# Dense attention: mask rows copied into PSUM by ScalarE instead of added by identity matmuls, and another table of heads per step

## The chip, the cores and the metric

The kernel runs on one core of a Trainium2 chip. The time is device microseconds of one execution. A core has five engines with programs of their own: PE (TensorE), DVE (VectorE), ACT (ScalarE), POOL (GpSimd) and SP (SyncE, which here only issues DMAs). They meet through semaphores, and each engine starts its instructions in the order of its program.

## What is computed

Two attention layers and two expert mixtures follow each other on the same 8 batches of 256 tokens, width 256. The change touches the first layer alone, a cross attention with 16 heads of 16 channels:

```
def _L0_xattn_ref(q, k, v, mask, Wq, bq, Wk, bk, Wv, bv, Wo, bo):
    qh, kh, vh = proj(q, Wq, bq), proj(k, Wk, bk), proj(v, Wv, bv)
    score = jnp.einsum('bhnd,bhmd->bhnm', qh, kh)
    score = jnp.where(mask, jnp.float32(-1000000000.0), score)
    attn = jax.nn.softmax(score, axis=-1)
    x = jnp.einsum('bhnm,bhmd->bhnd', attn, vh)
    return x.transpose(0, 2, 1, 3).reshape(B, N, D) @ Wo.T + bo
...
x = x + _L0_xattn_ref(_layernorm(x), ctx_1024, ctx_1024, mask, ...)
```

## The kernel before

**Two score passes.** Each head's scores are made twice. The first pass (`scores_q`, queries on partitions) is only for the row maximum: two matmuls of 256 columns, one for each half of the queries, write a bank of PSUM (`ps_s`, two banks, taken in turn), and behind each of them a second matmul of the identity with the rows of `floor` (a large negative number where a key is masked, zero elsewhere) is accumulated onto it (line 894). DVE's `maximum` (line 719) reduces the bank to one number for each query. The second pass (`scores_k`, keys on partitions) has the negated maximum as extra contraction rows, so what it writes can go straight to the exponential: ACT's Exp (line 644) into one of 8 buffers `pt`, then POOL multiplies by the 0/1 mask (line 478), then PE's `outputs` multiplies by the values and by ones (line 941) for four heads at a time; DVE divides (`normalise`), PE projects (`project_out`), DVE adds to x (`residual`).

**Three batches at once.** The loop `steps` goes over batches i, two to a turn, with the first two and the last two written out. Batch i has 16 steps, one head each. At step n PE issues, in this order, `scores_q` for the heads of batch i+1 that the table gives (`AHEAD[n]`, made from `number`), then `scores_k` of head n of batch i, then what the step carries: transposes of batch i+2 (step 0), its query projection (1), its key projection (4), the values of batch i+1 (6), `outputs` (3, for the batch before, and 7, 12, 15), the output projection of batch i-1 (8) and the turn of the maxima (10). DVE and ACT walk the same steps. On DVE, step 4 has its maxima, then `normalise` of batch i-1, then two steps of splitting queries into bf16 parts (`q_rest`, `q_low`); step 5 splits keys (`k_rest`), step 7 has `k_low` and the values' bias (`v_out`), step 9 `residual`. On ACT the step's Exp comes first and behind it copies and casts of batch i+2: x and context (step 0), the mask counts (1), the high part of queries (2), at step 4 two DMA issues, the keys' bias, the high part of keys and the middle part of queries, at step 7 the middle part of keys.

**What waits for what.** `scores_q` of head k waits for the maximum of head k-2 (its bank), for heads 0 and 8 also for the DMAs that stack the parts of queries and keys (`stack`). `scores_k` of head n waits for Exp n-2, and for head 0 also for the maxima's DMA (`max_rows`). Batches 0 to 6 look ahead to the maxima of another batch; batches 0 to 5 also prepare one. Ahead of the loop, PE makes the maxima of batch 0, head after head. SP's program holds, for each batch: the load of the context, 12 stack DMAs, the store of the parts (after `k_low`), 12 stack DMAs, `max_rows`.

Of the kernel before, what the change touches and what calls it, by code (L numbers as in the profile page):

```python
# [17 lines left out]
F32 = mybir.dt.float32  # L18
# [8 lines left out]
P = 128  # L27
# [77 lines left out]
def setup(nc, c, ins):  # L105

    with ExitStack() as st:
# [6 lines left out]
        bo_part = st.enter_context(nc.sbuf_tensor("bo_part", [1, 3, D], BF16))  # L114
        bo_rest = st.enter_context(nc.sbuf_tensor("bo_rest", [1, D], F32))
        one, less = (st.enter_context(nc.sbuf_tensor(n, [P, 1], F32)) for n in ("one", "less"))
        unseen = st.enter_context(nc.sbuf_tensor("unseen", [1, B * S], BF16))
# [6 lines left out]
        @block.sync  # L124
        def _(sp):
            for n in range(8):
                src = ins[f"L{n // 4}_xattn_{names[n % 4]}"]
                sp.dma_start(raw[n][:, :, :], src.rearrange("(t p) d -> p t d", p=P)).then_inc(s["raw"], 16)
            for dst, name in ((c.bq, "bq"), (c.bk, "bk")):
                for t in range(KT):  # L130
                    sp.dma_start(dst[:, t:t + 1], ins[f"L0_xattn_{name}"][t * P:(t + 1) * P].rearrange("(p o) -> p o", o=1)
                                 ).then_inc(s["bias"], 16)
            for dst, name in ((c.bv, "bv"), (c.bo, "bo")):
                sp.dma_start(dst[:, :], ins[f"L0_xattn_{name}"].partition_broadcast(P)).then_inc(s["bias"], 16)
            sp.wait_ge(s["bo_step"], 5)
            sp.dma_start(c.bo3[:, :], bo_part[:, :, :]).then_inc(s["bo_out"], 16)
            sp.wait_ge(s["unseen"], 1)
            sp.dma_start(c.unseen_dram.rearrange("(o b) k -> o (b k)", o=1), unseen[:, :]).then_inc(s["unseen_out"], 16)
            sp.wait_ge(s["unseen_out"], 16)
            sp.wait_ge(s["bias"], 6 * 16)  # L140
            sp.wait_ge(s["bo_out"], 16)
# [154 lines left out]
def attention(nc, c, ins, layer):  # L296
# [9 lines left out]
    with ExitStack() as st:  # L306
# [29 lines left out]
        else:  # L336
            rec = sb("rec", [P, S], F32)
            counts = [sb(f"counts{p}", [P, KT * S], I32) for p in range(2)]
            fall = mp[32:33, 0, :]
            names += " counts"  # L340
        s = sems(nc, f"a{layer}", names)
# [7 lines left out]

        number = (2, 2, 1, 0, 2, 0, 2, 2, 3, 2) if sparse else (4, 2, 0, 2, 3, 0, 2, 0, 2, 1)  # L350
        AHEAD = [range(sum(number[:n]), sum(number[:n + 1])) for n in range(H)]
# [41 lines left out]
        def _(sp):  # L393
# [31 lines left out]
            def max_rows(b, p):  # L425
# [4 lines left out]
                for a, (split, at) in enumerate((("m_step", step), ("m_parts", ready))):  # L430
                    row = SROWS + a * NC
                    sp.wait_ge(s[split], at)
                    sp.dma_start(qs[p][row:row + NC, :, :], mp[0:NC * H, a, :]).then_inc(s["m_rows"], 16)

            for b in range(2):
                load(b, b)
            sp.wait_ge(s["mark"], 3 if sparse else 2)
            for p in range(2):
# [8 lines left out]
            store_parts(1)  # L447
            stack(1, 1, 0)
            max_rows(0, 0)
            for i, p, has_max, has_prep in steps(sp):  # L450
# [7 lines left out]
                if has_max:  # L458
                    max_rows(i + 1, 1 - p)


# [71 lines left out]
        def _(act):  # L533
# [85 lines left out]
            def count_in(b, p):  # L619
                if later(b, 2):  # L620
                    act.wait_ge(s["p"], H * (b - 1))
                nc.scalar.copy(counts[p][:, :], c.allowed[:, bass.ds(b, 1), :].rearrange("p o q -> p (o q)")).then_inc(s["counts"], 1)

            def fall_in(b, p):

# [5 lines left out]
            if not sparse:  # L631
                fall_in(0, 0)
                fall_in(1, 1)
                count_in(0, 0)
            if sparse:
                act.wait_ge(s["cst"], 2)
                act.wait_ge(s["times"], 2)
                v_out(0, 0)
            for i, p, has_max, has_prep in steps(act):
                for n in range(H):  # L640
                    act.wait_ge(s["st_ps"], H * i + n + 1)
                    if later(i) or n >= PB:
                        act.wait_ge(s["o_ps"], ROUNDS * i + n // 4 - 1)
                    nc.scalar.activation(pt[:, n % PB, :], ps_st[:, n % 2, :], ACT.Exp).then_inc(s["p" if sparse else "exp"], 1)  # L644
                    if n == TURN_X and has_prep:
                        x_out(i + 2)
# [20 lines left out]
                if has_prep and not sparse:  # L667
                    fall_in(i + 2, p)
            if sparse:
                round_out(B - 1, ROUNDS - 1)  # L670
# [164 lines left out]
        def _(pe):  # L835
# [46 lines left out]
            def scores_q(b, p, n):  # L882
# [5 lines left out]
                if later(b) or n >= 2:  # L888
                    pe.wait_ge(s["max"], H * b + n - 1)
                for t in range(QT):  # L890
                    op = nc.tensor.matmul(ps_s[:, n % 2, t * S:(t + 1) * S], qs[p][0:SROWS, head(n), t * P:(t + 1) * P],  # L891
                                          ks[p][0:SROWS, head(n), :], start=True, stop=sparse)
                    if not sparse:
                        op = nc.tensor.matmul(ps_s[:, n % 2, t * S:(t + 1) * S], c.identb[:, :],  # L894
                                              c.floor[:, bass.ds(QT * b + t, 1), :].rearrange("p o k -> p (o k)"), start=False, stop=True)
                op.then_inc(s["s_ps"], 1)

            def max_turn(b):
# [46 lines left out]
            def project_out(b, p, t, qf_count):  # L945
# [10 lines left out]
                if t == QT - 1:  # L956
                    op.then_inc(s["y_ps"], 1)

            for b in range(2):
                turn_x(b)  # L960
# [638 lines left out]
def program(nc, ins, out):  # L1599
# [4 lines left out]
    with ExitStack() as st:  # L1604
# [8 lines left out]
        c.bq, c.bk = sb("bq", [P, KT]), sb("bk", [P, KT])  # L1613
        c.bv, c.bo = sb("bv", [P, D]), sb("bo", [P, D])
        c.ident = sb("ident", [P, P])
# [32 lines left out]
```

## Time and profile before

| | |
|---|---|
| median of 3 runs | 1041.41 us (1040.78 to 1047.7) |
| profiled execution | 1043.9 us |
| its span | 1042.1 us, so 1.8 us lie around it |
| PE, DVE, ACT, POOL busy over the span | 835.8, 647.5, 444.5, 418.4 us |
| mean granted clock of TensorE | 0.895 of full |

The span is one execution from the first to the last instruction. The dense attention takes the stretch from 41 us to about 328 us; the steady part of it, batches 1 to 5, begins at 120.38 us. Busy time of PE counts overlapping matmuls once; a matmul's row gives its whole duration, while the next may start earlier. In a timeline, an entry in brackets is the time for which the engine sat idle before the row, and what released it.

### The profile page before, as it was taken

How to read it: one execution, taken by the hardware profiler on the slowest of the kernel's cores; microseconds unless marked ns; L12 is line 12 of the kernel's file. 1: busy time of each engine (PE TensorE's matmuls, PEld its weight loads, DVE VectorE, ACT ScalarE, POOL GpSimd, SP SyncE). 2: the span in 40 equal slices, each digit the busy share in tenths (PEclk: the TensorE clock that was granted, in tenths of full speed). 3: DMA queues.
4: the chain of work that ended last, by engine and by line, in shares of the span. 5: the costliest groups of instructions: out<-in, count | busy, mean ns of one | idle time of the engine just before them, and what ended most of it. 6: DMA issues, size and time to landing. Idle time of an engine off the chain costs nothing. (4 is left out here: it accounts for less than half of the span.)

```text
span 1042.1 us, 19888 instructions
## 1 busy us (share of the span) xinstructions
PE 835.8 (80%) x6410; PEld 630.2 (60%) x6411; DVE 647.5 (62%) x1339; ACT 444.5 (43%) x727; POOL 418.4 (40%) x407
## 2 busy tenths in 40 slices
PE   1678899999985679999635789999885739999964
PEld 1445565666543679999522556666543729999941
DVE  4466688777744622222154579999986666656648
ACT  4333344544342244444122556666652215555520
POOL 1003666666783022232122255555454015555520
PEclk9788899999998579999957889999997559999987
DMA  6044454345510211111225654455410312222244
GB/s 191 23 132 118 88 143 123 115 117 121 122 47 26 76 36 37 36 40 27 69 58 146 144 125 138 131 130 143 134 44 15 119 21 67 68 73 68 70 131 142
DMA packets 128014, 95.23 MB, mean 91 GB/s; under 512 B 16168, under 2 KB 120907, under 8 KB 127820
## 3 DMA queue, kind: packets, MB, share of 16 engines
q1 hardware_dynamic: 104044, 57.57, 21.7%
q10 hardware_dynamic: 18336, 21.56, 6.4%
q0 software_dynamic: 5568, 15.25, 4.9%
q8 instruction: 37, 0.61, 0.3%
q14 instruction: 29, 0.24, 0.1%
HBM read 67.01 MB, written 26.50 MB: 90 GB/s over the span
## 5 line engine op out<-in xcount | busy, mean ns | idle before, releaser
L644 ACT ACTIVATE a_pt<-ps 128x512 f32<-128x512 f32 x256 | 145.0, 599 | 195.4 <-PE ps L914 178.3
L478 POOL TENSOR_TENSOR a_pt<-a_pt,a_counts 128x512 int32<-128x512 int32 x128 | 163.8, 1305 | 113.8 <-ACT a_pt L644 113.2
L719 DVE TENSOR_REDUCE a_m<-ps 128x2 f32<-128x512 f32 (+1 forms) x256 | 164.7, 680 | 71.7 <-PE ps L891 40.8
L1537 PE MATMUL ps<-f_xsT,f_w 128*128 128x128 f32 x1232 | 150.0, 278 | 0.0
L1537 PEld LDWEIGHTS ps<-f_xsT,f_w 128*128 128x128 f32 x1232 | 145.5, 195 | 0.1
L1567 PE MATMUL ps<-w,f_hT 128*128 x616 | 142.9, 380 | 2.2 <-DVE f_y L1396 1.4
L891 PE MATMUL ps<-a_ks,a_qs 96*128 96x256 bf16 x512 | 113.1, 290 | 34.4 <-DVE a_m L719 18.9
L1191 POOL DMA_INDIRECT results<-f_y,f_target x58 | 58.8, 1014 | 161.7 <-DVE f_y L1398 104.3
L1567 PEld LDWEIGHTS ps<-w,f_hT 128*128 128x128 f32 x616 | 112.6, 190 | 16.0 <-issue 3.0
L1369 DVE TENSOR_TENSOR f_hT<-ps,f_b 128x512 f32<-128x512 f32 (+1 forms) x58 | 50.2, 866 | 110.0 <-PE ps L1537 109.0
L748 DVE RECIPROCAL a_sums<-a_sums 128x128 f32<-128x128 f32 x128 | 112.8, 919 | 5.8 <-ACT a_out L598 5.8
L914 PE MATMUL ps<-a_qs,a_ks 99*128 99x256 bf16 (+1 forms) x512 | 95.7, 279 | 15.1 <-ACT a_pt L644 10.4
L1176 POOL DMA_INDIRECT f_xs<-normed,f_source x58 | 59.2, 1021 | 102.6 <-DVE f_source L1362 80.4
L891 PEld LDWEIGHTS ps<-a_ks,a_qs 96*128 96x128 bf16 x512 | 46.7, 101 | 84.3 <-DVE a_m L719 49.2
L1221 ACT COPY f_w<-w 128x1024 f32 (+1 forms) x58 | 76.7, 1325 | 26.7 <-issue 16.6
L1232 ACT ACTIVATE f_hT<-f_hT 128x512 f32<-128x512 f32 (+1 forms) x58 | 44.7, 770 | 87.9 <-DVE f_hT L1369 87.9
L914 PEld LDWEIGHTS ps<-a_qs,a_ks 99*128 99x128 bf16 (+1 forms) x512 | 44.9, 99 | 49.8 <-ACT a_pt L644 22.5
L941 PE MATMUL ps<-a_pt,a_vz 128*32 128x256 f32 x1024 | 70.4, 394 | 5.4 <-POOL a_pt L478 4.1
L941 PE MATMUL ps<-a_pt,den_ones 128*32 128x256 f32 x1024 | 69.7, 391 | 0.0
L894 PE MATMUL ps<-floor,identb 128*128 128x256 bf16 (+1 forms) x256 | 65.2, 284 | 0.0
L486 POOL TENSOR_TENSOR a_sums<-a_sums,a_times 128x256 f32<-128x256 f32 x32 | 23.3, 727 | 93.4 <-DVE a_sums L748 93.1
L941 PEld LDWEIGHTS ps<-a_pt,den_ones 128*32 128x32 f32 x1024 | 34.4, 113 | 23.4 <-issue 2.4
(234 smaller groups left out, 1222.2 us busy)
## 6 DMA issues: line engine op xcount, KB each, us to landing
w<-in_L_ffn_W ACTq DMA_DIRECT2D x32, 512.0 KB, 4.2
parts<-a_parts SPq DMA_DIRECT2D x32, 384.0 KB, 3.0
a_qs<-parts SPq DMA_DIRECT2D x192, 64.0 KB, 2.9
a_ks<-parts SPq DMA_DIRECT2D x192, 64.0 KB, 2.8
a_ctx<-in_ctx SPq DMA_DIRECT2D x16, 256.0 KB, 3.4
normed<-f_xn SPq DMA_DIRECT2D x8, 512.0 KB, 3.0
x<-in_x ACTq DMA_DIRECT2D x1, 2048.0 KB, 17.6
w<-results SPq DMA_DIRECT2D x4, 512.0 KB, 6.2
```

Of the source, the lines that this page charges most:

```text
L478: nc.gpsimd.tensor_tensor(bits, bits, counts[p][:, :], ALU.mult).then_inc(s["p"], 1)
L644: nc.scalar.activation(pt[:, n % PB, :], ps_st[:, n % 2, :], ACT.Exp).then_inc(s["p" if sparse else "exp"], 1)
L719: nc.vector.tensor_reduce(dst, src, AX.X, ALU.max).then_inc(s["max"], 1)
L748: nc.vector.reciprocal(quarter, quarter).then_inc(s["rec"], 1)
L891: op = nc.tensor.matmul(ps_s[:, n % 2, t * S:(t + 1) * S], qs[p][0:SROWS, head(n), t * P:(t + 1) * P], ks[p][0:SROWS, head(n), :], start=T ...
L894: op = nc.tensor.matmul(ps_s[:, n % 2, t * S:(t + 1) * S], c.identb[:, :], c.floor[:, bass.ds(QT * b + t, 1), :].rearrange("p o k -> p (o ...
L914: op = nc.tensor.matmul(ps_st[:, n % 2, t * S:(t + 1) * S], ks[p][0:KROWS, head(n), t * P:(t + 1) * P], qs[p][0:KROWS, head(n), :], start= ...
L941: op = nc.tensor.matmul(out, lhs, rhs, start=start, stop=stop, tile_position=(0, 32 * g), skip_group_check=not sparse)
L1176: nc.gpsimd.indirect_dma_start(out=xs[q][:, :], out_offset=None, in_=xn_dram[:, :], in_offset=bass.IndirectOffsetOnAxis(ap=source[:, j:j + ...
L1221: nc.scalar.copy(w1[p][:, :], c.w1[:, bass.ds(e * (KT * F), KT * F)]).then_inc(s["w1"], 1)
L1537: op = nc.tensor.matmul(ps_h[p][:, f * P:(f + 1) * P], w1[p][:, k * F + f * P:k * F + (f + 1) * P], xsT[p][:, k, :], start=k == 0, stop=k ...
L1567: op = nc.tensor.matmul(ps_y, hT[p][:, f, :], c.w2[:, bass.ds(e * (FT * D) + f * D, D)], start=f == 0, stop=f == FT - 1)
```

## The change

The identity matmuls go. Instead SP copies a batch's mask rows from `floor` into a buffer `fl`, ACT copies `fl` into the head's bank of `ps_s` (`fill`), and the two `scores_q` matmuls are issued without clearing, so that they accumulate onto what the fill wrote. PE writes both banks once at the start (`prime`), so that they are in the accumulating state. A fill waits for the maximum of head k-2, `scores_q` waits for the fill. On ACT, the fills of `AHEAD[n+1]` stand right behind Exp n; those of `AHEAD[0]` stand at the end of the batch before. `fl` is one buffer: its DMA waits until all 16 fills of a batch are done, and stands on SP behind `max_rows`. The table of heads per step becomes 2, 2, 1, 2, 2, 1, 2, 1, 2, 1. The output bias is held on one partition instead of 128.

```
-        number = (2, 2, 1, 0, 2, 0, 2, 2, 3, 2) if sparse else (4, 2, 0, 2, 3, 0, 2, 0, 2, 1)
+        number = (2, 2, 1, 0, 2, 0, 2, 2, 3, 2) if sparse else (2, 2, 1, 2, 2, 1, 2, 1, 2, 1)
...
+            def floor_in(b):
+                filled, = counts(H * b)
+                if later(b):
+                    sp.wait_ge(s["fill"], filled)
+                sp.dma_start(fl[:, :], c.floor[:, bass.ds(QT * b, QT), :].rearrange("p t k -> p (t k)")).then_inc(s["fl"], 16)
...
                 if has_max:
                     max_rows(i + 1, 1 - p)
+                if has_prep and not sparse:
+                    floor_in(i + 2)
...
+            def fill(b, n):
+                if n == 0:
+                    act.wait_ge(s["fl"], 16 * (b + 1))
+                if not (isinstance(b, int) and b == 0 and n < 2):
+                    act.wait_ge(s["max"], H * b + n - 1)
+                nc.scalar.copy(ps_s[:, n % 2, :], fl[:, :]).then_inc(s["fill"], 1)
...
+                act.wait_ge(s["primed"], 1)
+                for n in range(H):
+                    fill(0, n)
+                for n in AHEAD[0]:
+                    fill(1, n)
...
                     nc.scalar.activation(pt[:, n % PB, :], ps_st[:, n % 2, :], ACT.Exp).then_inc(s["p" if sparse else "exp"], 1)
+                    if not sparse and has_max and n + 1 < len(AHEAD):
+                        for k in AHEAD[n + 1]:
+                            fill(i + 1, k)
...
                 if has_prep and not sparse:
                     fall_in(i + 2, p)
+                    for n in AHEAD[0]:
+                        fill(i + 2, n)
...
                 if later(b) or n >= 2:
                     pe.wait_ge(s["max"], H * b + n - 1)
+                if not sparse:
+                    pe.wait_ge(s["fill"], H * b + n + 1)
                 for t in range(QT):
                     op = nc.tensor.matmul(ps_s[:, n % 2, t * S:(t + 1) * S], qs[p][0:SROWS, head(n), t * P:(t + 1) * P],
-                                          ks[p][0:SROWS, head(n), :], start=True, stop=sparse)
-                    if not sparse:
-                        op = nc.tensor.matmul(ps_s[:, n % 2, t * S:(t + 1) * S], c.identb[:, :],
-                                              c.floor[:, bass.ds(QT * b + t, 1), :].rearrange("p o k -> p (o k)"), start=False, stop=True)
+                                          ks[p][0:SROWS, head(n), :], start=sparse, stop=True, skip_group_check=not sparse)
                 op.then_inc(s["s_ps"], 1)
+
+            def prime():
+                for n in range(2):
+                    op = nc.tensor.matmul(ps_s[:, n, :], c.identb[:, :], c.floor[:, 0:QT, :].rearrange("p t k -> p (t k)"),
+                                          start=True, stop=True)
+                op.then_inc(s["primed"], 1)
```

On ACT, batch 1, steps 0 to 3 of the kernel before (`a_pt` are the exponentials, `a_xT`, `a_cT`, `a_counts` and `a_parts` the preparation):

```order
L644 ACTIVATE a_pt<-ps 128x512
L538 COPY a_xT<-ps 128x512
L544 COPY a_cT<-ps 128x512
L644 ACTIVATE a_pt<-ps 128x512
L622 CAST a_counts<-allowed 128x512
L644 ACTIVATE a_pt<-ps 128x512
L567 CAST a_parts<-a_qf 128x512
L644 ACTIVATE a_pt<-ps 128x512 x2
```

and of the change (line 645 is the fill, line 672 the exponential):

```order
L672 ACTIVATE a_pt<-ps 128x512
L645 CAST ps<-a_fl 128x512 x2
L552 COPY a_xT<-ps 128x512
L558 COPY a_cT<-ps 128x512
L672 ACTIVATE a_pt<-ps 128x512
L645 CAST ps<-a_fl 128x512
L636 CAST a_counts<-allowed 128x512
L672 ACTIVATE a_pt<-ps 128x512
L645 CAST ps<-a_fl 128x512 x2
L581 CAST a_parts<-a_qf 128x512
L672 ACTIVATE a_pt<-ps 128x512
L645 CAST ps<-a_fl 128x512 x2
```

One or two fills now stand between every two of the first ten exponentials, ahead of the step's other work.

On DVE, batch 1, the maxima (`a_m`) of steps 3 and 4 and what follows them up to the maxima of steps 8 and 9, before:

```order
L719 TENSOR_REDUCE a_m<-ps 128x2 x5
L737 RECIPROCAL a_rec<-ps 128x256
L741 TENSOR_TENSOR a_oT<-ps,a_rec 128x256
L383 TENSOR_TENSOR a_qf<-a_qf,a_parts 128x512
L389 TENSOR_TENSOR a_parts<-a_qf,a_parts 128x512
L383 TENSOR_TENSOR a_kf<-a_kf,a_parts 128x512
L719 TENSOR_REDUCE a_m<-ps 128x2 x2
L389 TENSOR_TENSOR a_parts<-a_kf,a_parts 128x512
L699 TENSOR_TENSOR a_vz<-ps,bv 128x8x16 x4
L719 TENSOR_REDUCE a_m<-ps 128x2 x3
```

and of the change:

```order
L752 TENSOR_REDUCE a_m<-ps 128x2 x4
L770 RECIPROCAL a_rec<-ps 128x256
L774 TENSOR_TENSOR a_oT<-ps,a_rec 128x256
L385 TENSOR_TENSOR a_qf<-a_qf,a_parts 128x512
L391 TENSOR_TENSOR a_parts<-a_qf,a_parts 128x512
L752 TENSOR_REDUCE a_m<-ps 128x2
L385 TENSOR_TENSOR a_kf<-a_kf,a_parts 128x512
L752 TENSOR_REDUCE a_m<-ps 128x2 x3
L391 TENSOR_TENSOR a_parts<-a_kf,a_parts 128x512
L732 TENSOR_TENSOR a_vz<-ps,bv 128x8x16 x4
L752 TENSOR_REDUCE a_m<-ps 128x2 x3
```

The maximum of head 9 has moved from before `normalise` to behind `q_low`, and those of heads 10 to 12 all stand between `k_rest` and `k_low`.

On SP, the end of batch 1, before (the store of parts, the stack of batch 3, the maxima's rows):

```order
L411 DMA parts<-a_parts 128x6x256 x2
L422 DMA a_qs<-parts 16x8x256 x6
L422 DMA a_ks<-parts 16x8x256 x6
L433 DMA a_qs<-a_mp 1x16x256 x2
```

and of the change:

```order
L413 DMA parts<-a_parts 128x6x256 x2
L424 DMA a_qs<-parts 16x8x256 x6
L424 DMA a_ks<-parts 16x8x256 x6
L435 DMA a_qs<-a_mp 1x16x256 x2
L441 DMA a_fl<-floor 128x512
```

The mask rows' DMA is the last of the batch.

## Rows read from the trace of the kernel before

**Rows 1.** Windows: busy time of each engine, granted clock, DMA share, in two batches

```profile
151.58:182.78 31.20, 28.76 (x270) 18.98 (x269) 25.29 (x38) 13.71 (x26) 20.66 (x16) 1.00 0.48 120
...
275.81:299.50 23.69, 22.45 (x230) 13.71 (x230) 15.35 (x26) 9.43 (x18) 17.89 (x15) 1.00 0.25 61
```

**Rows 2.** Windows: batch 3 cut at scores_k of head 4 and of head 9

```profile
core 0: us, PE busy (x) PEld busy (x) DVE busy (x) ACT busy (x) POOL busy (x), PEclk, DMA share, GB/s
182.28:191.44 9.16, 8.82 (x86) 6.61 (x84) 5.46 (x10) 4.38 (x8) 5.10 (x4) 1.00 0.21 59
191.44:203.02 11.58, 11.43 (x90) 8.04 (x88) 10.68 (x16) 5.47 (x10) 6.81 (x5) 1.00 0.47 149
203.02:213.47 10.45, 8.57 (x99) 4.33 (x97) 8.75 (x14) 3.85 (x7) 8.76 (x7) 1.00 0.46 125
```

**Rows 3.** Timeline of PE in batch 3: start, us, line, what, [idle before <-releaser]

```profile
189.58 0.28 PE L891 MATMUL ps<-a_ks,a_qs 96*128 96x256 bf16 x1
189.70 0.28 PE L894 MATMUL ps<-floor,identb 128*128 x1
...
191.44 0.38 PE L914 MATMUL ps<-a_qs,a_ks 99*128 99x256 bf16 x2
191.66 1.89 PE L862 MATMUL ps<-a_cT,wT 128*128 128x256 f32 x8
...
209.25 1.05 PE L941 MATMUL ps<-a_pt,den_ones 128*32 128x256 f32 x16
210.76 0.28 PE L891 MATMUL ps<-a_ks,a_qs 96*128 96x256 bf16 x1 [0.46 <-DMA a_ks<-parts]
...
213.47 0.38 PE L914 MATMUL ps<-a_qs,a_ks 99*128 99x256 bf16 x2
```

**Rows 4.** Timeline of ACT in batch 3, steps 0 and 4

```profile
182.78 0.60 ACT L644 ACTIVATE a_pt<-ps 128x512 f32<-128x512 f32 x1 [4.90 <-PE ps L914]
183.27 0.58 ACT L538 COPY a_xT<-ps 128x512 f32<-128x512 f32 x1
...
193.59 0.84 ACT L560 ACTIVATE a_kf<-ps,bk 128x256 f32<-128x256 f32 x2 [1.13 <-PE ps L862]
...
195.09 0.62 ACT L571 CAST a_parts<-a_qf 128x512 bf16<-128x512 f32 x1
195.61 1.08 ACT L644 ACTIVATE a_pt<-ps 128x512 f32<-128x512 f32 x2
```

**Rows 5.** Timeline of DVE in batch 3, steps 4 to 8

```profile
190.24 2.10 DVE L719 TENSOR_REDUCE a_m<-ps 128x2 f32<-128x512 f32 x3 [1.54 <-PE ps L894]
192.25 1.75 DVE L737 RECIPROCAL a_rec<-ps 128x256 f32<-128x256 f32 x1
...
194.37 0.68 DVE L383 TENSOR_TENSOR a_qf<-a_qf,a_parts 128x512 f32<-128x512 f32 x1
195.81 0.69 DVE L389 TENSOR_TENSOR a_parts<-a_qf,a_parts 128x512 bf16<-128x512 f32 x1 [0.75 <-ACT a_parts L571]
196.42 1.77 DVE L383 TENSOR_TENSOR a_kf<-a_kf,a_parts 128x512 f32<-128x512 f32 x1
...
199.31 1.79 DVE L389 TENSOR_TENSOR a_parts<-a_kf,a_parts 128x512 bf16<-128x512 f32 x1
201.02 0.87 DVE L699 TENSOR_TENSOR a_vz<-ps,bv 128x128 f32<-128x128 f32 x4
```

**Rows 6.** Timeline of SP in batch 3: the last issue of the batch

```profile
208.91 1.18 SPq L433 DMA_DIRECT2D a_qs<-a_mp  x2
```

**Rows 7.** DMA issues of batch 3: KB each, median us to landing

```profile
a_qs<-parts SPq DMA_DIRECT2D x13, 64.0 KB, 3.0
a_ks<-parts SPq DMA_DIRECT2D x12, 64.0 KB, 2.6
...
a_ks<-unseen_keys ACTq DMA_DIRECT2D x1, 8.0 KB, 2.3
```

**Rows 8.** Windows: 6.8 us of batch 0, behind 2.27 us without matmuls

```profile
106.64:113.46 6.82, 6.78 (x47) 2.91 (x48) 2.10 (x4) 1.68 (x3) 3.74 (x3) 0.51 0.90 155
```

**Rows 9.** Timeline of PE where it sat idle for over 2 us

```profile
83.24 0.37 PE L891 MATMUL ps<-a_ks,a_qs 96*128 96x256 bf16 x1 [2.93 <-issue]
...
106.68 0.39 PE L891 MATMUL ps<-a_ks,a_qs 96*128 96x256 bf16 x1 [2.27 <-DVE a_m L719]
...
321.33 1.79 PE L941 MATMUL ps<-a_pt,a_vz 128*32 128x256 f32 x16 [2.90 <-POOL a_pt L478]
```

More of the change, by code:

```diff
@@ L115, in setup @@
         bo_rest = st.enter_context(nc.sbuf_tensor("bo_rest", [1, D], F32))
+        c.bo = st.enter_context(nc.sbuf_tensor("bo", [1, D], F32))
         one, less = (st.enter_context(nc.sbuf_tensor(n, [P, 1], F32)) for n in ("one", "less"))
@@ L133, in _ @@
             for dst, name in ((c.bv, "bv"), (c.bo, "bo")):
-                sp.dma_start(dst[:, :], ins[f"L0_xattn_{name}"].partition_broadcast(P)).then_inc(s["bias"], 16)
+                sp.dma_start(dst[:, :], ins[f"L0_xattn_{name}"].partition_broadcast(dst.shape[0])).then_inc(s["bias"], 16)
             sp.wait_ge(s["bo_step"], 5)
@@ L339, in attention @@
             fall = mp[32:33, 0, :]
-            names += " counts"
+            names += " counts primed fill fl"
+            fl = sb("fl", [P, QT * S], BF16)
         s = sems(nc, f"a{layer}", names)
@@ L433, in max_rows @@
                     sp.dma_start(qs[p][row:row + NC, :, :], mp[0:NC * H, a, :]).then_inc(s["m_rows"], 16)
+            def floor_in(b):
[3 more added lines that the diff above has]
+                sp.dma_start(fl[:, :], c.floor[:, bass.ds(QT * b, QT), :].rearrange("p t k -> p (t k)")).then_inc(s["fl"], 16)
             for b in range(2):
                 load(b, b)
+            if not sparse:
+                floor_in(0)
             sp.wait_ge(s["mark"], 3 if sparse else 2)
@@ L448, in _ @@
             stack(1, 1, 0)
+            if not sparse:
+                floor_in(1)
             max_rows(0, 0)
@@ L889, in scores_q @@
                     pe.wait_ge(s["max"], H * b + n - 1)
+                if not sparse:
+                    pe.wait_ge(s["fill"], H * b + n + 1)
                 for t in range(QT):
                     op = nc.tensor.matmul(ps_s[:, n % 2, t * S:(t + 1) * S], qs[p][0:SROWS, head(n), t * P:(t + 1) * P],
-                                          ks[p][0:SROWS, head(n), :], start=True, stop=sparse)
-                    if not sparse:
-                        op = nc.tensor.matmul(ps_s[:, n % 2, t * S:(t + 1) * S], c.identb[:, :],
-                                              c.floor[:, bass.ds(QT * b + t, 1), :].rearrange("p o k -> p (o k)"), start=False, stop=True)
+                                          ks[p][0:SROWS, head(n), :], start=sparse, stop=True, skip_group_check=not sparse)
                 op.then_inc(s["s_ps"], 1)
+            def prime():
[3 more added lines that the diff above has]
+                op.then_inc(s["primed"], 1)
             def max_turn(b):
@@ L957, in project_out @@
                     op.then_inc(s["y_ps"], 1)
+            if not sparse:
+                prime()
             for b in range(2):
@@ L1613, in program @@
         c.bq, c.bk = sb("bq", [P, KT]), sb("bk", [P, KT])
-        c.bv, c.bo = sb("bv", [P, D]), sb("bo", [P, D])
+        c.bv = sb("bv", [P, D])
         c.ident = sb("ident", [P, P])
```

## The prediction

> **What bounds the kernel now.** I read the windows of whole batches first, then the windows of one batch cut at two landmarks, then the timelines of PE, ACT, DVE and SP inside it. In the steady batches PE is busy for 28.8 of 31.2 us, DVE for 25.3, POOL for 20.7, ACT for 13.7, at the full granted clock [rows 1]. So PE looks like the bound and ACT like the place with room: this is what the change trades on. Cut into three, the batch shows where that holds. From head 0 to head 4 of `scores_k` (9.16 us) and from head 4 to head 9 (11.58 us) PE is nearly full, but in the second stretch DVE is busy for 10.68 us as well; in the third (10.45 us) PE has gaps [rows 2]. The reader should see two engines at their limit in the second stretch, and that PE hides it only because its work does not wait for the other's one step later: `scores_q` of several heads are queued early, and `scores_k` n waits for Exp n-2.
>
> **What is removed.** An identity matmul costs PE the distance to the next start, 0.12 us [rows 3], not its duration of 0.28. 256 of them are 31 us, 3.8 us in a batch. This is the most that PE can give back. The new table also leaves two heads, not four, ahead of `scores_k` 0, where PE now spends 210.76 to 213.47, 2.7 us [rows 3].
>
> **What is added.** A fill is a 128x512 copy on ACT from SBUF to PSUM, which no row shows. PSUM to SBUF took 0.58, SBUF to SBUF 0.62, and the next instruction starts 0.5 after a copy's or Exp's start [rows 4]. I take 0.6 to the end and 0.5 to the next start, as the forms have the same size; 0.4 (half of the 0.84 for two half-size pieces [rows 4]) and 0.8 are my bounds. About ten fills of a batch lie in series, so 0.1 us is 1 us in a batch, and the bounds are worth 14 us either way over seven batches. [...] No row of this kernel shows ScalarE writing PSUM, so the sum goes by the rows above.
>
> **The new ring.** The fills of step n+1 stand behind Exp n, `scores_q` waits for them, and PE's `scores_k` n+1 stands behind `scores_q`. So Exp n+1 now waits for Exp n by way of ACT and PE: pair of matmuls 0.38 [rows 3], 0.1 to ACT (182.66 to 182.78 [rows 2, 4]), 0.5 to the fill, 0.6 for it (0.5 more for a second one), 0.1 back, 0.22 for the `scores_q` pair: 1.9 us for a step with one fill, 2.4 with two. Nine steps (four and five of them) make 19.6 us, no less than the 20.7 us that heads 0 to 9 take now [rows 2], and all other work that lies in the ring comes on top. I follow one batch from t = 0, the issue of `scores_k` 4.
>
> *Head 4 to head 9.* On DVE, maxima 7 and 8 run to 1.4 (0.70 each), `normalise` takes 2.1 to 3.5, `q_rest` 0.68 to 4.2 [rows 5]. The cast on ACT that waits for it starts at 4.3 instead of 195.09, or 3.65 [rows 4]; `q_low` starts at 5.0, and only 0.6 later [rows 5] maximum 9, which used to be ahead of all this. It ends at 6.35. Exp 5 was at 4.8, but behind it fill 11 waits for maximum 9 until 6.45, and Exp 6 is queued behind the fill on ACT and behind `scores_q` 11 on PE: 7.85, where it now starts at 4.7. Then `k_rest` (1.77 [rows 5]) delays maximum 10 to 8.8, with it fill 12 to 8.9, `scores_k` 7 to 9.8 and Exp 7 to 10.3. Fills 13 and 14 hold the cast that `k_low` needs until 11.8 to 12.4; `k_low` ends at 14.2 (1.7), `v_out` at 15.0 (0.87), maximum 13 at 15.7, fill 15 at 16.4, and `scores_k` 9 is issued at 16.7. Before: 11.6. Price 5.1 us.
>
> *Head 9 to head 0 of the next batch.* From the end of `k_low` (201.02) to the end of the maxima's DMA issue (210.09) SP needs 9.1 us [rows 5, 6], mostly the stack DMAs, one after the other. The mask rows' DMA is issued behind them: 23.3. It moves 128 KB; 64 KB land after 2.6 to 3.0 us, 8 KB after 2.3 [rows 7]. I take 2.8, bounds 2.3 and 4: it lands at 26.1. Fills 0 and 1 follow to 27.3, `scores_k` 0 at 27.6, 10.9 after head 9. Before: 10.45; so the 2 us that the shorter queue of heads saves are spent on waiting for this DMA. Price 0.5 us. "DMA: Bandwidth & Descriptors" of the Trainium skill (section "Anatomy of one DMA — SWDGE (gpsimd) path") fits 2.0 us and the bytes at 436 GB/s, for another issuing path: an estimate of 2.3 us here, 0.5 us less in a batch. The 64 KB rows lie above that fit, so 2.8 stays.
>
> *Head 0 to head 4.* Exp 0 at 0.5, fills 2 and 3 at 1.0 and 1.5, and only then the copies of x and context, to 3.1; Exp 1 and the query projection (1.8; its like is 1.89 to the last result [rows 3]) wait for these. `scores_q` 4 lies behind the projection, `scores_k` 2 at 5.2; two fills and a ring to `scores_k` 3 at 7.65; `outputs`, twice 0.9 (1.05 with the tail [rows 3]), and two pairs: `scores_k` 4 at 10.1. Before: 9.16. Price 0.9 us.
>
> Together 37.7 instead of 31.2 us, 6.5 in a batch. Batches 1 to 5: 32.5. Batch 0 has no `normalise` and no `outputs` of an earlier batch in it: 4. Batch 6 prepares nothing, so DVE holds few fills: I take 5, between 3 and 6.5. The maxima of batch 0: the fill adds 0.6 to a cycle of two heads, 4.8 us over eight, of which the 2.93 us that PE then waits [rows 9] covers most: 2, bounds 0 and 5. Sum 43.5 us. The single DMAs at the start, `prime` and the smaller bias fall into waits there: nothing, at most 1 us if that cover is gone.
>
> **The clock.** Three times the rows show PE without work for 2.3 to 2.9 us [rows 9]; behind the one in batch 0 the granted clock is 0.51, that is 1.2 of 2.4 GHz, for 6.8 us [rows 8], and after the last one 16 matmuls of `outputs` take 1.79 us for 1.05 of their like [rows 3, 9]. By the schedule above PE stands still for about 3.6 us ahead of `scores_q` 10 and for 2.5 ahead of head 0 in every batch, where the batches now keep the full clock [rows 1]. At half clock the values' projection takes 3.5 for 1.8, which pushes maximum 12 and all behind it by 1.7; behind the other gap the query projection does the like. Both in full would be 3.7 us in a batch; partly filling the gaps, I take 2: 14 us over seven batches. Bounds 0 and 26.
>
> Sum: 43.5 + 14 = 57.5 us on the profiled 1043.9, which stands 2.5 above the median of 1041.4: **1099 us**.
>
> **Rivals.** (1) *The ring without the clock*: waits as above, but PE's work so spread that the clock stays: 1041.4 + 43.5 = 1085. For it: half-clock stretches end where PE has work again, as in batch 0 [rows 8]; against: the clock row and the long matmuls behind the gaps [rows 8, 9]. (2) *PE was the bound*: the fills slip into ACT's 17 us of idle time a batch, PE gains some 3.3 of the 3.8 us a batch, over seven batches 23 us: 1018. It needs fills that are issued a step ahead; it decides as soon as a fill does not stand behind the Exp whose successor waits for it. In the printed order it does. (3) *Even*: the ring alone (19.6 for 20.7), the shorter head of a batch (2 us), against the DVE waits at half of my price and the late DMA: within 5 us of 1041. (4) *Worse*: both half-clock stretches in full (12 more), a landing of 4 us (7) and a fill of 0.8 us (14): 1132.
>
> **Numbers.** Chances: the forecast 0.50, (1) 0.25, (3) 0.09, (2) 0.09, (4) 0.07. The forecast's own range, with the fill's bounds, is 1080 to 1118. From 1042 to 1122 I leave out (2), about half of (3) and most of (4), under 0.2. About 1% is what a measurement can tell here: faster by over 1% 0.09, within it 0.08, slower 0.83.
>
> **What would show it.** Right: a batch of 37 to 40 us; ACT's fills with idle time in front released by DVE maxima, above all at heads 11, 12 and 15; Exp's wait released by `scores_k` at 1.9 to 2.4 us a step; head 0 released by way of a fill that the mask rows' DMA released; PE below 26 us busy at full clock, and stretches at half. Wrong: batches of 28 us with PE still full (rival 2), or fills far from 0.6 us.

## The result, and the profile after

The changed kernel takes 1093.73 us (median of 4 runs, 1091.29 to 1100.14), the kernel before beside it 1042.09 us: a ratio of 1.0484, 95% interval 1.0439 to 1.0529. It is slower by 4.8%; the text ahead forecast 1099 us. The profiled execution took 1092.18 us, its span is 1090.4 us where it was 1042.1, and the mean granted clock is 0.868 where it was 0.895. The ratios, here and below, leave out slow executions; there was one, of 2808.7 us, with the mask rows early and one gap filled.

First the costliest groups of the page after (line, engine, operation, out<-in, count | busy us, mean ns | idle us ahead, mostly released by):

```profile
L752 DVE TENSOR_REDUCE a_m<-ps 128x2 f32<-128x512 f32 (+1 forms) x256 | 164.7, 681 | 127.9 <-PE ps L927 126.4
...
L927 PE MATMUL ps<-a_ks,a_qs 96*128 96x256 bf16 x512 | 103.3, 306 | 80.2 <-ACT ps L645 59.5
...
L645 ACT CAST ps<-a_fl 128x512 f32<-128x512 bf16 x128 | 72.9, 590 | 30.6 <-DVE a_m L752 15.4
```

A fill (line 645) takes 0.59 us. The score matmuls (line 927) now stand idle for 80 us in all, 59.5 of them until a fill ends, and the maxima (line 752) wait for the scores in turn. The windows show the batch that starts at 164.17, cut at Exp 0, 4 and 9, and then batches 0 and 6 (us, busy us and count of each engine, granted clock, DMA share, GB/s):

```profile
core 0: us, PE busy (x) PEld busy (x) DVE busy (x) ACT busy (x) POOL busy (x), PEclk, DMA share, GB/s
164.17:174.28 10.11, 7.85 (x71) 4.95 (x69) 4.89 (x9) 7.86 (x15) 5.08 (x4) 1.00 0.47 58
174.28:191.52 17.24, 13.61 (x84) 8.74 (x82) 10.70 (x19) 9.15 (x18) 6.42 (x5) 0.80 0.39 113
191.52:202.16 10.64, 7.38 (x89) 3.57 (x88) 8.39 (x12) 4.95 (x10) 8.77 (x7) 1.00 0.59 133
...
86.06:127.31 41.25, 30.44 (x196) 18.59 (x195) 19.69 (x32) 22.06 (x41) 20.16 (x16) 0.74 0.38 102
...
315.82:348.62 32.80, 24.60 (x210) 13.06 (x210) 16.91 (x29) 16.79 (x31) 18.36 (x16) 0.84 0.15 48
```

Against [rows 2] the middle stretch grew most, from 11.58 to 17.24 us, and it is the one at a reduced clock (0.80). PE is busy for 28.8 of 38.0 us, where it was 28.8 of 31.2 [rows 1]: the identity matmuls are gone, but a part of the rest runs at half clock, and there are gaps in it. Batches 1 to 5 take 36.7 to 39.2 us, batch 0 took 32.92 and takes 41.25, batch 6 takes 32.80 where it took 23.69 [rows 1]. Added up the seven batches grew by 50.5 us, and the work ahead of the first exponential shrank by 1.4.

PE's timeline shows the two places where it stands still in the batch of the windows (start, us, line, what, [idle before <-releaser]):

```profile
179.55 0.61 PE L927 MATMUL ps<-a_ks,a_qs 96*128 96x256 bf16 x2 [3.13 <-ACT ps L645]
180.58 0.61 PE L927 MATMUL ps<-a_ks,a_qs 96*128 96x256 bf16 x2 [0.43 <-ACT ps L645]
...
181.41 3.62 PE L911 MATMUL ps<-wT,a_cT 128*128 128x256 f32 x8
...
200.60 0.91 PE L927 MATMUL ps<-a_ks,a_qs 96*128 96x256 bf16 x4 [2.23 <-ACT ps L645]
```

Ahead of `scores_q` 10 PE is idle for 3.13 us; behind it the values' projection takes 3.62 us, where eight matmuls of that size took 1.89 [rows 3]. Ahead of head 0 of the next batch it is idle for 2.23. DVE's and ACT's timelines show what the first gap waits for:

```profile
178.61 0.69 DVE L391 TENSOR_TENSOR a_parts<-a_qf,a_parts 128x512 bf16<-128x512 f32 x1 [0.75 <-ACT a_parts L585]
179.22 0.68 DVE L752 TENSOR_REDUCE a_m<-ps 128x2 f32<-128x512 f32 x1
179.82 1.15 DVE L385 TENSOR_TENSOR a_kf<-a_kf,a_parts 128x512 f32<-128x512 f32 x1
180.90 1.28 DVE L752 TENSOR_REDUCE a_m<-ps 128x2 f32<-128x512 f32 x2
...
188.10 0.69 DVE L391 TENSOR_TENSOR a_parts<-a_kf,a_parts 128x512 bf16<-128x512 f32 x1 [1.91 <-ACT a_parts L585]
```

```profile
177.89 0.62 ACT L585 CAST a_parts<-a_qf 128x512 bf16<-128x512 f32 x1 [0.39 <-DVE a_qf L385]
178.41 0.59 ACT L672 ACTIVATE a_pt<-ps 128x512 f32<-128x512 f32 x1
178.90 0.59 ACT L645 CAST ps<-a_fl 128x512 f32<-128x512 bf16 x1
179.94 0.59 ACT L645 CAST ps<-a_fl 128x512 f32<-128x512 bf16 x1 [0.45 <-DVE a_m L752]
...
199.96 1.11 ACT L645 CAST ps<-a_fl 128x512 f32<-128x512 bf16 x2 [2.81 <-DMA a_fl<-floor]
```

The gap ends with fill 10 (178.90). That stands behind Exp 5 (178.41), and Exp 5 behind the cast at 177.89, which waits for `q_rest` on DVE. Maximum 9 starts at 179.22, behind `q_low`, as the prediction placed it; fill 11 (179.94) is released by it, and holds `scores_q` 11 until 180.58. The last row answers for the second gap: fills 0 and 1 of the next batch wait 2.81 us for the mask rows. The DMA issues from 90 to 340 us give their landing (count, KB each, median us):

```profile
a_fl<-floor SPq DMA_DIRECT2D x6, 128.0 KB, 2.7
```

So far the trace tells the story of the prediction. Which part of the change each wait belongs to it does not tell: the fills and the new table came together.

### The profile page after: what moved, and what is told of

Same layout as the page of the kernel before. It is cut to its first block and busy times, and to the rows that moved or that the text cites. A ratio compares the mean times of both kernels' runs of the same rounds, so it can differ in the third digit from the quotient of the medians.

```text
span 1090.4 us, 19620 instructions
## 1 busy us (share of the span) xinstructions
PE 836.4 (77%) x6155; PEld 615.1 (56%) x6157; DVE 637.3 (58%) x1339; ACT 511.5 (47%) x855; POOL 416.2 (38%) x407
## 5 line engine op out<-in xcount | busy, mean ns | idle before, releaser
L492 POOL TENSOR_TENSOR a_pt<-a_pt,a_counts 128x512 int32<-128x512 int32 x128 | 161.5, 1280 | 167.9 <-ACT a_pt L672 167.9
L927 PE MATMUL ps<-a_ks,a_qs 96*128 96x256 bf16 x512 | 103.3, 306 | 80.2 <-ACT ps L645 59.5
L927 PEld LDWEIGHTS ps<-a_ks,a_qs 96*128 96x128 bf16 x512 | 40.4, 102 | 141.8 <-DVE a_m L752 48.6
L954 PE MATMUL ps<-a_qs,a_ks 99*128 99x256 bf16 (+1 forms) x512 | 99.5, 287 | 16.1 <-ACT a_pt L672 10.4
L1263 ACT COPY f_w<-w 128x1024 f32 (+1 forms) x58 | 76.6, 1325 | 26.7 <-issue 16.7
L645 ACT CAST ps<-a_fl 128x512 f32<-128x512 bf16 x128 | 72.9, 590 | 30.6 <-DVE a_m L752 15.4
```

What stands on the lines that cost most here:

```text
L492: nc.gpsimd.tensor_tensor(bits, bits, counts[p][:, :], ALU.mult).then_inc(s["p"], 1)
L645: nc.scalar.copy(ps_s[:, n % 2, :], fl[:, :]).then_inc(s["fill"], 1)
L954: op = nc.tensor.matmul(ps_st[:, n % 2, t * S:(t + 1) * S], ks[p][0:KROWS, head(n), t * P:(t + 1) * P], qs[p][0:KROWS, head(n), :], start= ...
L1263: nc.scalar.copy(w1[p][:, :], c.w1[:, bass.ds(e * (KT * F), KT * F)]).then_inc(s["w1"], 1)
```

## The experiments

Each group of runs had the kernel before beside it on the same chip (medians of 1043.4 to 1046.3 us), so I compare ratios to it; 1% is 10.4 us, and the differences below are worked out that way.

| kernel | ratio to before, 95% | us over before |
|---|---|---|
| changed kernel, again | 1.0496 (1.0467 to 1.0524) | +51.8 |
| new table alone | 1.0130 (1.0111 to 1.0149) | +13.6 |
| new table alone, one gap filled | 1.0077 (1.0050 to 1.0104) | +8.0 |
| fills with the old table | 1.0551 (1.0516 to 1.0586) | +57.5 |
| no mask in the scores, old table | 0.9899 (0.9878 to 0.9919) | -10.5 |
| same, idle matmuls in step 0 | 0.9881 (0.9846 to 0.9916) | -12.4 |
| no mask in the scores, new table | 1.0055 (1.0036 to 1.0074) | +5.7 |
| changed, mask rows issued early | 1.0380 (1.0357 to 1.0403) | +39.7 |
| changed, two gaps filled | 1.0353 (1.0315 to 1.0392) | +36.9 |
| changed, rows early and one gap filled | 1.0305 (1.0258 to 1.0352) | +31.8 |
| changed, fills ahead of Exp | 1.0432 (1.0393 to 1.0472) | +45.1 |
| changed, two gaps filled, fills doubled | 1.0962 (1.0930 to 1.0994) | +100.4 |

The changed kernel was run once more for these differences:

> The changed kernel itself, beside the other kernels of this stage, so that differences to it can be taken on one chip: 1094 us, 1.048 times the kernel before.

It came to 1096.09 us, 1.0496 times the kernel before.

**The table or the fills.** The two halves of the change were run apart. The table alone:

```diff
-        number = (2, 2, 1, 0, 2, 0, 2, 2, 3, 2) if sparse else (4, 2, 0, 2, 3, 0, 2, 0, 2, 1)
+        number = (2, 2, 1, 0, 2, 0, 2, 2, 3, 2) if sparse else (2, 2, 1, 2, 2, 1, 2, 1, 2, 1)
```

> The kernel before, with the new table of heads alone: the identity matmuls stay and ScalarE copies nothing. The main theory puts the loss on the copies (a ring through ScalarE, and mask rows that land late), not on the table: 1045 us, between 1030 and 1060, with batches of 31 to 32 us as before. The rival, by which the even spread itself puts maxima behind VectorE's k_rest and k_low and costs the 5 us between heads 4 and 9: 1075 us or more, with batches of 36.

It took 1060.14 us, 0.1 us past the upper end of what I gave the main theory, and half-way to the rival. The three stretches of one batch, again cut at Exp 0, 4 and 9, then PE and DVE in the middle one:

```profile
183.68:192.99 9.31, 9.01 (x85) 6.87 (x86) 5.96 (x12) 4.49 (x9) 6.30 (x5) 1.00 0.24 65
192.99:209.51 16.52, 13.88 (x98) 9.46 (x96) 11.06 (x19) 5.46 (x10) 6.42 (x5) 0.90 0.42 127
209.51:217.72 8.21, 7.24 (x88) 3.52 (x86) 6.75 (x10) 3.85 (x8) 7.53 (x7) 1.00 0.37 106
```

```profile
195.19 0.27 PE L891 MATMUL ps<-a_ks,a_qs 96*128 96x256 bf16 x1
...
198.44 0.28 PE L891 MATMUL ps<-a_ks,a_qs 96*128 96x256 bf16 x1 [2.64 <-DVE a_m L719]
...
199.11 2.86 PE L878 MATMUL ps<-wT,a_cT 128*128 128x256 f32 x8
```

```profile
197.08 0.69 DVE L389 TENSOR_TENSOR a_parts<-a_qf,a_parts 128x512 bf16<-128x512 f32 x1 [0.75 <-ACT a_parts L571]
197.69 0.68 DVE L719 TENSOR_REDUCE a_m<-ps 128x2 f32<-128x512 f32 x1
198.29 1.15 DVE L383 TENSOR_TENSOR a_kf<-a_kf,a_parts 128x512 f32<-128x512 f32 x1
```

This kernel has not one fill in it, and yet the middle stretch takes 16.52 us, with a gap in PE nearly as long (2.64 us), the same maximum between `q_low` and `k_rest`, and a slow projection behind the gap. One head differs: here `scores_q` 10 is issued at 195.19, and it is `scores_q` 11 that waits, for maximum 9, which frees its bank; in the changed kernel PE stops a head earlier, at fill 10. 4.9 of the 5.7 us by which the changed kernel's middle stretch grew come with the table alone. The last stretch pays 2.2 of them back (8.21 for 10.45 [rows 2]), the shorter queue of heads that the prediction named. The other half, the fills with the old table:

> The changed kernel with the old table (4, 2, 0, 2, 3, 0, 2, 0, 2, 1). The main theory: a step with 3 or 4 heads goes through two buffers with a copy, a score and a maximum each, one after the other, so head 0 of a batch waits for the mask rows and then for two heads more, about 2.5 us a batch later, and the other steps win a part of that back: 1100 us, between 1085 and 1120. The rival (the table is the cause, the copies cost nothing): 1042 us.

1104.64 us, as expected: +57.5 us. The two halves alone make 71 us and together 51.8: with fills the even spread is worth 5.7 us (the two intervals just overlap), without them it costs 13.6.

**What the identity matmuls had cost.** From the kernel before only the second matmul of each pair was taken out:

```diff
-                                          ks[p][0:SROWS, head(n), :], start=True, stop=sparse)
-                    if not sparse:
-                        op = nc.tensor.matmul(ps_s[:, n % 2, t * S:(t + 1) * S], c.identb[:, :],
-                                              c.floor[:, bass.ds(QT * b + t, 1), :].rearrange("p o k -> p (o k)"), start=False, stop=True)
+                                          ks[p][0:SROWS, head(n), :], start=True, stop=True)
```

> The kernel before without its identity matmuls and with no copies in their place; the mask is left out of the maximum pass (the maximum is taken over all keys, the weights are still masked). It is what the change would be if the copies were free. If PE's work was the bound, all 31 us of the removed matmuls come off: 1011 us, between 1005 and 1018. The main theory has only the stretches where PE is the last to end bound by it, and VectorE's maxima and the ring of scores and exponentials elsewhere: 1030 us, between 1020 and 1040. If PE was nowhere the bound: 1042 us.

1036.89 us: 10.5 of 31 us come off, against rival 2 of the prediction. Batches 2 and 3 are as long as before, 31.19 us, while batch 1, at the full clock, takes 30.14. The stretches of batch 3 show why:

```profile
178.87:187.99 9.12, 8.55 (x71) 6.29 (x70) 4.99 (x10) 4.59 (x9) 5.09 (x4) 0.85 0.21 58
187.99:199.34 11.35, 10.65 (x80) 6.90 (x78) 10.56 (x16) 5.47 (x11) 6.91 (x5) 1.00 0.51 157
199.34:210.06 10.72, 8.15 (x90) 3.96 (x89) 9.19 (x14) 3.85 (x7) 8.76 (x7) 0.95 0.49 135
```

The granted clock has fallen to 0.85 in the first (0.83 to 0.87 in batches 2 to 4), behind a last stretch in which PE has more pauses than before; in the middle DVE is busy for 10.56 of 11.35 us and little is to be had. Five idle matmuls between the second and third score of step 0 test this:

```diff
                         for k in AHEAD[n]:
                             scores_q(i + 1, 1 - p, k)
+                            if not sparse and later(i) and n == 0 and k == 1:
+                                pe.wait_ge(s["m_parts"], i + 1)
+                                for _ in range(5):
+                                    nc.tensor.matmul(M1, c.identb[:, :], c.floor[:, 0:QT, :].rearrange("p t k -> p (t k)"), start=True, stop=True)
```

> The kernel before without its identity matmuls and with no copies (the mask left out of the maximum pass), with five idle matmuls per batch between the second and third score of step 0. Without them the clock stands at half in the first 2.9 us of batches 2 to 5, where 1.9 were enough. If the fallen clock gives back what the removed matmuls save, batches of 31.2 us fall to 30.2: 1032 us where the version without idle matmuls takes 1036 (both beside a kernel before of 1045). The rival (VectorE holds the batch at 31.2 anyway): 1036.

1032.29 us. The time's intervals overlap, the profile does not: the same batch takes 30.07 us, and its first stretch 8.18 at the full clock.

```profile
178.04:186.22 8.18, 7.41 (x71) 5.24 (x70) 5.17 (x10) 4.36 (x8) 5.09 (x4) 1.00 0.23 67
```

So in these batches the clock had taken back what the matmuls saved. The larger part of the 31 us was never to be had: even at the full clock a batch is 1.1 us shorter, not 3.8, as the middle stretch, which DVE nearly fills, and the last one still take 11.36 and 10.53 us. This version is faster than both kernels. Its maximum runs over masked keys too, so it is to be had only where no masked score stands so far above the others that their exponentials vanish. The new table without any mask in the scores, the change with fills that cost nothing:

> The kernel before with the new table and without its identity matmuls, no copies in their place (the mask left out of the maximum pass): the change as it would be if ScalarE's copies cost nothing. The main theory: VectorE's order under the new table sets the batch at 33 to 34 us as it does with the identity matmuls, so little comes off the 1060 us that the table alone gave: 1053 us, between 1045 and 1058, and the copies' own price is some 40 us. The rival, by which the spread was made for scores without identity matmuls and pays only there: 1035 us or less, beside 1037 with the old table.

1050.32 us: the table costs 16 us here too (1.0055 against 0.9899), and the fills' whole price is 1.0496 less 1.0055, 46 us. With the old table it is 68 us (1.0551 less 0.9899), so the price depends on the order of heads.

**The late mask rows.** In the changed kernel their issue was put between the query rows and the key rows of `stack`:

```diff
                         sp.dma_start(dst[slot * DK:(slot + 1) * DK, heads, :],
                                      c.parts_dram[n, part].rearrange("(h d) q -> d h q", d=DK)[:, heads, :]).then_inc(done, 16)
+                    if between is not None and n == 0:
+                        between()
...
-                    stack(i + 2, p, 0)
+                    stack(i + 2, p, 0, None if sparse else lambda: floor_in(i + 2))
...
-                if has_prep and not sparse:
-                    floor_in(i + 2)
```

> The changed kernel with the mask rows' transfer issued between the query rows and the key rows of the next batch instead of last in SP's queue, some 4 us earlier. If the landing holds fill 0 (waits of 1.4 to 2.9 us in six batches, 12.7 us in all), most of these come off: 1081 us, between 1077 and 1086, and the stretch from head 9 to the next head 0 takes about 8.5 us instead of 10.25. The rival, by which the maximum rows' transfer or another wait stands right behind it: 1092 us.

1087.33 us, 12 us less by ratio than the changed kernel, but the stretch came to 9.25 us, not 8.5. The fills wait for no transfer any more. PE does, at `scores_k` 0 right behind them:

```profile
235.96 0.61 PE L927 MATMUL ps<-a_ks,a_qs 96*128 96x256 bf16 x4
237.81 0.39 PE L954 MATMUL ps<-a_qs,a_ks 99*128 99x256 bf16 x2 [1.24 <-DMA a_qs<-a_mp]
...
239.19 0.65 PE L872 MATMUL ps<-ident,a_ctx 128*128 128x128 f32 x4 [0.45 <-DMA a_ctx<-in_ctx]
```

Both theories had a part of it: the landing was the wait, and the maximum rows, now the last of the batch in SP's queue, stand right behind it.

**The clock.** Idle matmuls in the changed kernel's two gaps, whose results nothing reads (`idle_work(n)` issues n of them, the identity with mask rows):

```diff
+                        if not sparse and has_prep and n == 6:
+                            pe.wait_ge(s["kf"], prepared)
+                            idle_work(11)
+                        if not sparse and later(i) and n == 0:
+                            pe.wait_ge(s["m_parts"], i + 1)
+                            idle_work(9)
                         for k in AHEAD[n]:
                             scores_q(i + 1, 1 - p, k)
```

> The changed kernel with idle identity matmuls into the unused bank M1 in its two longest gaps of PE: 11 ahead of scores_q 10, 9 ahead of head 0. They compute nothing that is read. If the clock's falls are a cost of their own (0.23 us for each us at half clock, some 1.5 us a batch), the granted clock of the attention stays full after batch 0 and 7 to 11 us come off: 1084 us where the changed kernel takes 1094. The rival (the gaps are waits on ScalarE and VectorE alone, and the slow matmuls lie beside them): 1094 us.

1082.59 us, 14.9 us less than the changed kernel by ratio. The three stretches of a batch:

```profile
195.93:206.05 10.12, 7.54 (x68) 4.63 (x66) 4.74 (x9) 7.87 (x16) 5.08 (x4) 1.00 0.31 54
206.05:220.82 14.77, 13.47 (x95) 8.24 (x93) 10.69 (x19) 9.15 (x18) 6.42 (x5) 1.00 0.43 133
220.82:230.50 9.68, 8.84 (x96) 4.19 (x95) 7.37 (x11) 4.96 (x9) 8.77 (x7) 1.00 0.56 137
```

The granted clock is full in all three, and 2.5 us of the middle stretch are gone. The gap is still there, only filled; what it had cost beyond its own length was the slow matmuls behind it. The same 11 idle matmuls in the kernel with the table alone:

> The kernel before with the new table (identity matmuls kept, no copies) and 11 idle matmuls ahead of scores_q 10. The table alone gave 1060 us and a stretch of 16.5 us from Exp 4 to Exp 9, with PE idle for 2.64 us ahead of scores_q 10 and at half clock behind it; the changed kernel with its two gaps filled had 14.8 us there. If the table's loss between heads 4 and 9 is half of it the fallen clock, the stretch is 14.8 us here too and the batch 32.3: 1050 us, between 1046 and 1054, beside a kernel before of 1045. The rival (VectorE's order alone makes the 16.5 us): 1060 us.

1051.41 us, as the first theory had it:

```profile
179.96:189.28 9.32, 9.00 (x85) 6.86 (x86) 5.97 (x12) 4.49 (x8) 6.34 (x5) 1.00 0.28 72
189.28:204.20 14.92, 14.43 (x108) 9.71 (x107) 11.08 (x19) 5.47 (x10) 6.43 (x5) 1.00 0.46 142
204.20:212.40 8.20, 7.24 (x88) 3.52 (x86) 6.75 (x10) 3.85 (x7) 7.53 (x7) 1.00 0.44 120
```

Set beside the rows above it, these settle the middle stretch. With the clock kept it takes 14.92 us with identity matmuls and 14.77 with fills: there the fills cost no more than what they replace. That is not nothing. With the new table and neither of the two the stretch takes 15.50 us at a clock of 0.89, with the identity matmuls 16.52 at 0.90, so by estimate either form of the mask costs some 1 us there. And with early rows and one gap filled:

> The early transfer of the mask rows and the 11 idle matmuls ahead of scores_q 10 together. If the two costs lie in different places of the batch they add up: about 10 us of the transfer and 6 to 8 of the clock, 1077 us where the changed kernel takes 1094. If they overlap, 1082 or more. Either way some 30 us of the loss stay, which by the main theory are the ring's and VectorE's order's.

1076.58 to 1080.56 us; by ratio 20 us of the 51.8 are gone. The two gains make 27 singly, but only one of the gaps is filled here, and the intervals are too wide to tell 20 from 27. The three stretches of its batch 4 take 10.81, 14.77 and 8.40 us. The steady batches (33.0 to 35.6 us) stand 1.8 us on the mean above the 32.4 of the table with its gap filled. A larger part of what is left lies elsewhere: batch 0 takes 39.2 us there and 30.7 with the table alone, batch 6 takes 33.4 and 27.1.

**The ring.** Fills ahead of Exp, which takes the exponential out of it:

```diff
                 for n in range(H):
+                    if not sparse and has_max and n + 1 < len(AHEAD):
+                        for k in AHEAD[n + 1]:
+                            fill(i + 1, k)
                     act.wait_ge(s["st_ps"], H * i + n + 1)
```

> The changed kernel with the copies for step n+1 issued ahead of Exp n on ScalarE instead of behind it. The ring of a step is then score, maximum, copy, score, without the exponential in it. If the ring through Exp is what paces the steps, steps of 2.3 to 2.7 us fall to about 2.0, and 5 to 12 us come off: 1086 us where the changed kernel takes 1094. The rival (VectorE's maxima pace the steps, and Exp now waits behind copies that wait for maxima, so that pairs of heads and their sums come later): 1094 to 1110 us.

1090.67 us, 6.7 us less by ratio with overlapping intervals, at the low end of what was expected: exponentials come in bursts (1.2 and 5.4 us apart) behind fills that wait for maxima. Last, every fill made twice:

```diff
+                act.wait_ge(s["fill"], 2 * (H * b + n) + 1)
+                nc.scalar.copy(ps_s[:, n % 2, :], fl[:, :]).then_inc(s["fill"], 1)
```

> The changed kernel with the idle matmuls in both gaps (1083 us beside a kernel before of 1046), and every copy of the mask rows made twice, the second behind the first. If the copies stand on the ring that paces steps 1 to 9, their 14 copies a batch each add up to 0.6 us: 1120 us, between 1105 and 1140, steps with two heads longer by about 1.2 us and steps with one by 0.6. The rival, by which maxima and transfers pace the steps and a copy of 0.59 us lies hidden beside them: 1090 us or less.

1145.94 us, beyond what I expected: 64 us by ratio more than with single fills, 9.6 us in a steady batch (44.4 against 34.8 on the mean of five), as much as 16 copies of 0.59 us in a row. Two stretches of a batch:

```profile
227.75:244.41 16.66, 12.08 (x70) 6.82 (x69) 5.80 (x11) 12.03 (x23) 5.07 (x4) 0.70 0.09 24
244.41:262.16 17.75, 13.84 (x94) 8.11 (x94) 10.37 (x18) 13.11 (x24) 6.43 (x5) 1.00 0.37 116
```

The middle stretch grows by 3.0 us (from 14.77) for seven more copies, which are 4.1 us in a row; the first one grows by 6.5, of which a part is its clock of 0.70. So a second copy finds little cover, even in the stretch where the first cost no more than the matmuls that it replaced.

## Why the prediction came out where it did

**The fill**: 0.6 us taken, 0.59 measured. The Trainium skill ("ScalarE: Activation LUTs", section "Step-by-step: what each stage is for") states that ScalarE writes PSUM faster than SBUF. That shows little here: 0.59 stands between the 0.58 and 0.62 of [rows 4].

**The mask rows**: 2.8 us to land taken, 2.7 measured, issue 22.9 us behind `scores_k` 4 (23.3 forecast). The estimate of 2.3 by the Trainium skill ("DMA: Bandwidth & Descriptors", section "Anatomy of one DMA — SWDGE (gpsimd) path") would have been 0.4 short. The stretch from head 9 to head 0 was forecast at 10.9 us and takes 10.6 here, and early rows show 12 us in all to hang on it. The wait is the one that was forecast; its price came out lower, as over batches 1 to 5 the stretch takes 9.0 to 10.6 us, on the mean 10.0 where it was 10.4 between the exponentials.

**Head 0 to head 4**: 10.1 forecast, 10.11 measured between the exponentials. On the way `scores_k` 2 and 3 come 5.3 and 7.6 us behind `scores_k` 0, where 5.2 and 7.65 were worked out. This step held. Where batch 6 has little else in its way, the ring stands bare on PE:

```profile
317.05 0.89 PE L927 MATMUL ps<-a_ks,a_qs 96*128 96x256 bf16 x4 [1.27 <-ACT ps L645]
...
319.42 0.59 PE L927 MATMUL ps<-a_ks,a_qs 96*128 96x256 bf16 x2 [1.27 <-ACT ps L645]
...
321.70 1.10 PE L927 MATMUL ps<-a_ks,a_qs 96*128 96x256 bf16 x4 [1.27 <-ACT ps L645]
...
328.29 0.38 PE L927 MATMUL ps<-a_ks,a_qs 96*128 96x256 bf16 x2 [1.27 <-ACT ps L645]
...
330.15 0.38 PE L927 MATMUL ps<-a_ks,a_qs 96*128 96x256 bf16 x2 [1.27 <-ACT ps L645]
```

A step with two fills takes 2.37 us (from 317.05, at a granted clock of 0.86), where 2.4 was worked out, and one with a single fill 1.86 at the full clock (from 328.29), where it was 1.9. The step with a single fill from 319.42 took 2.28 us at a granted clock of 0.50: behind pauses of 0.98 and 1.27 us, and no longer one, the clock had fallen here too.

**Head 4 to head 9** is the step that failed, though its number looks right (16.7 forecast, 17.24 measured). "The new ring" put the 5.1 us there on Exp waiting for Exp through fills. The table alone takes 16.52 us there, without one fill; with the clock kept it is 14.92 with identity matmuls and 14.77 with fills. What the walk through the batch had right is DVE's order and the first half: maximum 9 stands behind `q_low`, maxima 10 and 11 behind `k_rest`, and Exp 6 comes 7.8 us behind `scores_k` 4 (7.85 forecast). But `scores_q` 11 waits for maximum 9 whoever wrote the mask. And the bare size was 1.9 us too large, mostly because `k_rest` and `k_low` were taken at about the 1.77 and 1.79 us of [rows 5] and took 1.15 and 0.69 (see the end). A fallen clock worth 2.5 us, which the prediction had put on top of it, filled the difference; that the numbers agree is luck.

**The clock**: 14 us forecast for it, 14.9 come off with both gaps filled. Gaps of 3.13 and 2.23 us were forecast as 3.6 and 2.5. But the table makes the first gap by itself, and 5.6 us come off there too (13.6 against 8.0). Rival 1, the ring without the clock's falls, was priced at 43.5 us; without the falls in batches 1 to 5 it is 36.9.

**The batches at the ends**: batch 0 was priced at 4 us and 2 for the clock and grew by 8.3; batch 6 at 5 and 2 and grew by 9.1. In batch 0, at a granted clock of 0.74, the clock seems to be the term that was too small. The three projections in it took 1.89 us each before, and still do with the table alone; here they take 5.1 us more, for 2 forecast, though not all of that need lie on the path:

```profile
89.75 3.62 PE L895 MATMUL ps<-a_xT,wT 128*128 128x256 f32 x8
...
98.88 3.62 PE L895 MATMUL ps<-a_cT,wT 128*128 128x256 f32 x8
...
107.15 3.57 PE L911 MATMUL ps<-wT,a_cT 128*128 128x256 f32 x8
```

The maxima ahead of batch 0 were priced at 2 and cost nothing that can be seen, the stretch being 46.5 us in both. Batches 1 to 5 grew by 33.1 us, where 32.5 and 10 for the clock were forecast. So the misses cancel in part: the profiled execution is 48.3 us longer, for 57.5 forecast.

**Rival 2**, PE as the bound, fell twice: the fills do stand behind the Exp, and even with nothing in their place the identity matmuls are worth 10.5 us. **What would show it**: batches of 37 to 40 us are there (36.7 to 39.2), and so is head 0's wait for the mask rows. Fills wait for maxima at heads 11 and 15, but fill 12 stands right behind Exp 6. PE below 26 us busy is not there, as half-clock matmuls hold it at 27.6 to 31.8; with both gaps filled it is 29.9, of which 4.7 are idle matmuls, so some 25 at the full clock.

What stays open: the fills' price in batches 0 and 6 (8.5 and 6.3 us with early rows, against the table alone) was not taken apart by a run. No run filled the ring's short pauses, so how much of it the fallen clock costs there and how much the ring itself is not shown.

## What to carry to other kernels

Work taken off the busiest engine pays only in stretches where that engine ends last, and where the gap it leaves costs no clock: 31 us of matmuls were worth 10.5, and two batches gained nothing until idle matmuls filled the hole. Before work is moved onto an idle engine, look at what that engine's queue waits for: a copy behind an exponential whose successor waits for the copy makes a ring, however idle the engine is. And run a table and the edit that it was drawn up for apart, since a stretch can be forecast to half a microsecond and still be put on the wrong half.

## What was not expected of the hardware

The same VectorE instruction, `k_low` (two operands in SBUF, 128x512), took 1.79 us before [rows 5] and 0.69 after. Its overlap with GpSimd's mask multiply fits that. Before, and then after:

```profile
196.28 4.27 POOL L478 TENSOR_TENSOR a_pt<-a_pt,a_counts 128x512 int32<-128x512 int32 x3 [2.48 <-ACT a_pt L644]
```

```profile
179.08 1.34 POOL L492 TENSOR_TENSOR a_pt<-a_pt,a_counts 128x512 int32<-128x512 int32 x1 [2.86 <-ACT a_pt L672]
...
186.53 1.28 POOL L492 TENSOR_TENSOR a_pt<-a_pt,a_counts 128x512 int32<-128x512 int32 x1 [2.94 <-ACT a_pt L672]
```

Before, `k_rest` began 0.14 us into the first of three multiplies and ended 0.65 us after that one's 1.26 us were over; after, `k_rest` (179.82) ended 0.55 us behind a multiply that ended at 180.42, and `k_low` (188.10) found GpSimd idle since 187.81. With the table alone `k_low` took 1.29 us and ended 0.54 behind a multiply. VectorE's instruction seems to wait out the other's and then run its 0.69 us. The Trainium skill ("SBUF — State Buffer", section "Who interferes with whom") says that a VectorE instruction with two SBUF inputs contends with a GpSimd one that reads SBUF, and the traces agree. If so, slower exponentials, which space the multiplies out, made part of VectorE's queue faster; no run here tried it by itself.
